# Graph network layer, 8 cores: normalisation chain moved to GpSimd and ScalarE, transposed input copied whole first, first L transpose split by VectorE, fewer filler matmuls

## The chip, the cores and the metric

The kernel runs on all 8 cores of one Trainium2 chip. Each core has TensorE (PE, matrix products), VectorE (DVE), ScalarE (ACT), GpSimd (POOL) and a queue that issues DMAs (SP). The metric is the device time in microseconds of the slowest core. The cores don't talk to each other: each takes two of the sixteen batches.

## The reference

```python
def _L0_gnn_ref(x, adj_mx, alpha_train, w, d, fc_in_w, fc_in_b, vt):
    x0 = x
    h = jnp.einsum('bnd,ed->bne', x, fc_in_w) + fc_in_b
    alph = jax.nn.sigmoid(alpha_train)[:, None]
    w_eff = w * jnp.clip(d, 0.0, 1.0) @ w.T
    dt = 1 / 8
    def euler_step(h, _):
        ax = jnp.einsum('nm,bmd->bnd', adj_mx, h)
        f = alph * 0.5 * (ax - h) + h @ w_eff - h + x0
        return (h + dt * f, None)
    h, _ = jax.lax.scan(euler_step, h, None, length=8)
    return h
h = jnp.maximum(_layernorm(x, axis=-1), 0.0)      # x: (16, 512, 128), adj: (512, 512)
out = x + _L0_gnn_ref(h, adj, ...)
```

## The kernel before

A step of the recurrence is linear, h becomes L h + h R' + const, with L a 512 x 512 node matrix (from the adjacency and the gate) and R a 128 x 128 feature matrix. The eight steps are therefore done as four giant steps with L squared; what the feature side contributes is gathered into coefficient matrices C (eight blocks of 128 columns, built from powers of R) and G (the bias). T = 4 tiles of 128 nodes, NB = 2 batches per core, D = 128 features.

All products are fp32 accurate: a matrix is split into a rounded "hi" part and the remainder "lo", and `product` does hi x hi, hi x lo, lo x hi (lines 319 to 321). So nearly each matrix passes three times over an engine: a hi copy on ScalarE, a lo subtraction on VectorE, then PE. The R powers, the transposes and the products of first_s and fr are plain fp32 matmuls.

There are no loops at run time. Each engine has a list written out by hand and runs it in order; semaphores tie the lists together. PE's list: 25 warm-up matmuls of zeros (line 460), the R powers with filler matmuls between them (462 to 467), the transposes of L column by column (`transpose_l`, 354) interleaved with the sums for L squared (`l2_high_part` 362, `l2_low_parts` 367 and 370), `fr` (340, the input matrix times the R powers), the transposes of the normalised input (`transpose_x0`, 383) between the last L squared products (`l2_last`, 376), `first_s` (403, which reads `x0T`, the transposed input), `make_z`, `make_g(1)`, `step(0)`, eight q products that read C and x0T (`make_q`, 422), and steps 1 to 3.

What feeds them around the change: VectorE builds L (`make_l`, 517; `first_row_of_l`, 528), the lo parts of L and of its transposes (`l_low`, `lt_low`), the statistics of x by bn_stats (545), a chain of eight tiny instructions on 128x8 tiles that turns them into mean and reciprocal standard deviation (676 to 693, with the square root on ScalarE, 291), `normed` for both batches (551, eight instructions), sums for C (`add_c`, 621), and at the end C_lo(1) (723) and the bias sums B (728). C_lo(0) is done by GpSimd (195), which does little else: the identity, the diagonal blocks (191) and xq (199). ScalarE takes the hi parts: `lt_high` 236, `l_high` 232, `x0T_high` 244, `x0_high` 240, and `x0T_whole` 256, which copies the transposed input itself, and only after VectorE has finished the lo part of the same PSUM bank.

Of the kernel before, what the change touches and what calls it, by code (L numbers as in the profile page):

```python
# [39 lines left out]
WARM_UP = 25  # L40
FILL_R = (5, 5, 8)
# [7 lines left out]
def build(nc, x0_rows, x1_rows, adj_column0, adj_row0, adj_shell1, adj_shell2, adj_shell3, columns, matrices, fc_b, out):  # L49
# [8 lines left out]
    with ExitStack() as ctx:  # L58
# [87 lines left out]
        C_chain, C_set, C_hi_set, C_even_lo_set, C_odd_lo_set = (  # L146
            sem(n) for n in ("C_chain", "C_set", "C_hi_set", "C_even_lo_set", "C_odd_lo_set"))
# [3 lines left out]
        ln_chain, std_set, normed_set, x0_hi_set, x0_lo_set = (  # L151
            sem(n) for n in ("ln_chain", "std_set", "normed_set", "x0_hi_set", "x0_lo_set"))
# [28 lines left out]
        def _(pool):  # L181
# [20 lines left out]
        def _(act):  # L202
# [302 lines left out]
        def _(dve):  # L505
# [280 lines left out]
```

## Time and profile before

| what | value |
|---|---|
| time, median of 3 runs | 72.69 us (72.63 to 72.78) |
| the profiled execution | 72.65 us |
| its span, slowest core (core 1) | 70.9 us; all cores 70.2 to 70.9 |
| PE busy | 65.7 us, 93% |
| PE weight loads busy | 56.4 us, 80% |
| VectorE busy | 52.6 us, 74% |
| ScalarE busy | 25.6 us, 36% |
| GpSimd busy | 7.1 us, 10% |

The profile is one execution, and times in it are counted from the first instruction of the core. Matmuls are pipelined, and their ends are modelled: a matmul is shown busy until its result is out, so a hole in PE's stream shows as idle only in so far as it is longer than this tail. Starts are measured; the distance from one start to the next is the better measure of what a matmul costs. The time outside the span, 72.65 - 70.9, is start and end of the program.

### The profile page before, as it was taken

The numbers are of one execution on the slowest core, as the hardware profiler recorded it, in microseconds if no ns is written. First come the engines' busy times: TensorE is split into PE (matmuls) and PEld (weight loads), VectorE is DVE, ScalarE is ACT, GpSimd is POOL, SyncE is SP. The second block draws the span as 40 slices with busy tenths as digits, with TensorE's granted clock in tenths as the row PEclk, the third lists the DMA queues.
The fourth block names the chain that finished last, engine by engine and source line by source line (L and its number), as shares of the span: only waits on it lengthen the run. The fifth ranks groups of instructions, "written<-read, shape, count | busy, mean of one in ns | idle before, by whom it ended". The sixth has DMA issues, their size and how long they took to land.

```text
span 70.9 us, 1138 instructions; the slowest of 8 cores (70.2 to 70.9 us)
## 1 busy us (share of the span) xinstructions
PE 65.7 (93%) x411; PEld 56.4 (80%) x411; DVE 52.6 (74%) x149; ACT 25.6 (36%) x60; POOL 7.1 (10%) x16
## 2 busy tenths in 40 slices
PE   4999999999999869999999999999999999999920
PEld 4987487888648458867999888888899999999910
DVE  1447998997799979999999998697882850870530
ACT  5741779943006385685143001021120620540000
POOL 5180000000000000000070004043040000000000
PEclk9999999999999999999999999999999999999998
DMA  0978940000000000000000000000000000000142
GB/s 1 192 178 250 266 150 0 0 9 0 5 0 0 0 0 5 0 0 0 0 9 0 0 0 0 0 0 0 0 0 0 0 9 0 0 0 0 55 168 73
DMA packets 2021, 2.43 MB, mean 34 GB/s; under 512 B 224, under 2 KB 1504, under 8 KB 2016
## 3 DMA queue, kind: packets, MB, share of 16 engines
q1 hardware_dynamic: 2016, 2.36, 11.9%
q8 instruction: 3, 0.05, 0.3%
q14 instruction: 2, 0.02, 0.1%
HBM read 1.84 MB, written 0.52 MB: 33 GB/s over the span
## 4 chain that ended last, share of the span: by engine, by line
PE 92%; issue 2%; DVE 1%
PE ps_acc L321 11%; PE ps_acc L320 11%; PE ps_acc L319 10%; PE ps_acc L325 5%; PE ps_tp L321 5%; PE ps_tp L319 5%; PE ps_tp L320 5%; PE ps_st L320 4%; PE ps_st L321 4%; PE ps_st L319 4%; PE ps_acc L362 4%; PE ps_acc L370 4%; PE ps_acc L367 4%; PE ps_tp L403 3%; PE ps_tp L330 3%; PE ps_st L354 2%
## 5 line engine op out<-in xcount | busy, mean ns | idle before, releaser
L265 ACT ACTIVATE S_hi<-S 128x256 fp32r<-128x256 f32 x12 | 5.0, 418 | 19.5 <-DVE S L597 19.5
L321 PE MATMUL ps_acc<-S_hi,L2T_lo 128*128 128x256 f32 x32 | 8.9, 280 | 0.0
L320 PE MATMUL ps_acc<-S_lo,L2T_hi 128*128 128x256 f32 x32 | 8.9, 279 | 0.0
L319 PE MATMUL ps_acc<-S_hi,L2T_hi 128*128 128x256 f32 x32 | 8.9, 279 | 0.0
L621 DVE SCALAR_TENSOR_TENSOR C<-R,C 128x128 f32<-128x128 f32 x25 | 7.1, 324 | 0.3
L507 DVE TENSOR_TENSOR S_lo<-S,S_hi 128x256 fp32r<-128x256 f32 (+1 forms) x14 | 7.0, 506 | 0.3 <-ACT S_hi L265 0.3
L320 PEld LDWEIGHTS ps_acc<-S_lo,L2T_hi 128*128 128x128 f32 x32 | 6.0, 188 | 0.0
L319 PEld LDWEIGHTS ps_acc<-S_hi,L2T_hi 128*128 128x128 f32 x32 | 6.0, 187 | 0.0
L321 PEld LDWEIGHTS ps_acc<-S_hi,L2T_lo 128*128 128x128 f32 x32 | 6.0, 188 | 0.0
L325 PE MATMUL ps_acc<-warm 128*128 128x128 bf16 x43 | 4.7, 288 | 1.0 <-DVE warm L639 1.0
L325 PEld LDWEIGHTS ps_acc<-warm 128*128 128x128 bf16 x43 | 4.3, 137 | 1.3 <-DVE warm L639 1.0
L597 DVE TENSOR_TENSOR S<-ps_acc,q 128x256 f32<-128x256 f32 x6 | 2.5, 425 | 2.7 <-PE ps_acc L321 2.5
L195 POOL TENSOR_TENSOR C_lo<-C,C_hi 128x512 fp32r<-128x512 f32 x1 | 1.4, 1425 | 30.8 <-ACT C_hi L308 30.8
L321 PE MATMUL ps_tp<-S_hi,L2T_lo 128*128 128x256 f32 x16 | 4.5, 280 | 0.0
L321 PE MATMUL ps_st<-S_hi,L2T_lo 128*128 128x256 f32 x16 | 4.5, 280 | 0.0
L320 PE MATMUL ps_st<-S_lo,L2T_hi 128*128 128x256 f32 x16 | 4.5, 280 | 0.0
L319 PE MATMUL ps_st<-S_hi,L2T_hi 128*128 128x256 f32 x16 | 4.5, 279 | 0.0
L319 PE MATMUL ps_tp<-S_hi,L2T_hi 128*128 128x256 f32 x16 | 4.5, 279 | 0.0
L320 PE MATMUL ps_tp<-S_lo,L2T_hi 128*128 128x256 f32 x16 | 4.5, 279 | 0.0
L199 POOL TENSOR_TENSOR xq<-q,xs 128x256 f32<-128x256 f32 x4 | 3.0, 743 | 12.1 <-DVE q L587 12.1
L362 PE MATMUL ps_acc<-LT_hi,L_hi 128*128 128x512 f32 x12 | 3.6, 422 | 0.0
L587 DVE TENSOR_TENSOR q<-ps_acc,B 128x512 f32<-128x512 f32 x4 | 2.8, 688 | 1.1 <-PE ps_acc L321 1.0
(145 smaller groups left out, 165.2 us busy)
## 6 DMA issues: line engine op xcount, KB each, us to landing
xs<-x_rows SPq DMA_DIRECT2D x2, 256.0 KB, 6.2
out<-y SPq DMA_DIRECT2D x4, 128.0 KB, 2.1
adj_sb<-adj_shell SPq DMA_DIRECT2D x1, 320.0 KB, 5.4
adj_sb<-adj_column SPq DMA_DIRECT2D x1, 256.0 KB, 3.9
adj_sb<-adj_row SPq DMA_DIRECT2D x1, 192.0 KB, 3.9
adj_sb<-adj_shell SPq DMA_DIRECT2D x1, 192.0 KB, 6.2
mats<-matrices SPq DMA_DIRECT2D x1, 128.0 KB, 6.2
cols<-columns SPq DMA_DIRECT2D x1, 67.0 KB, 1.8
```

The source lines that it names most:

```text
L199: nc.gpsimd.tensor_tensor(xq[:, t], q[:, t, :, GIANT - 1, :], xs[:, :, t, :], ALU.add).then_inc(xq_set, 1)
L265: nc.scalar.activation(S_hi[(s + 1) % 2][:, t], S[:, t], ACT.Copy).then_inc(S_hi_set, 1)
L319: nc.tensor.matmul(o, a[0], b[0], start=start, stop=False)
L320: nc.tensor.matmul(o, a[0], b[1], start=False, stop=False)
L321: return nc.tensor.matmul(o, a[1], b[0], start=False, stop=stop)
L325: nc.tensor.matmul(ps_acc[T - 1][:, 0:P], warm[:], warm[:], start=True, stop=True)
L362: nc.tensor.matmul(ps_acc[m][:], L_hi[:, k, m, :], LT_hi[:, k, :], start=(k == 0), stop=False)
L367: nc.tensor.matmul(ps_acc[m][:], L_hi[:, k, m, :], LT_lo[:, k, :], start=False, stop=False)
L370: nc.tensor.matmul(ps_acc[m][:], L_lo[:, k, m, :], LT_hi[:, k, :], start=False, stop=False)
L507: return nc.vector.tensor_tensor(lo, full, hi.bitcast(F32), ALU.subtract)
L587: nc.vector.tensor_tensor(q[:, t, b].rearrange("p j d -> p (j d)"), ps_q[n % 4][:], B[:, t], ALU.add).then_inc(q_set, 1)
L621: nc.vector.scalar_tensor_tensor(c_k, matrix, factor, so_far, ALU.mult, ALU.add).then_inc(C_chain, 1)
```

## The change

The chain of small instructions goes from VectorE to GpSimd, in twelve instructions (GpSimd has a negated mean in addition), and only the reciprocal stays on VectorE. ScalarE centres batch 1 (four instructions) ahead of `lt_high(3)` and scales it behind it; VectorE normalises batch 0 alone. `x0T` is copied whole, with the Relu, as the first thing ScalarE does with each PSUM bank, and its hi and lo parts are taken from that copy. `LT_hi(0)` is made by VectorE, the R copy of blocks 3 and 4 by ScalarE. `C_lo(0)` goes from GpSimd to VectorE. The warm-up has 22 matmuls for 25, the filler groups 4, 4, 4 for 5, 5, 8.

```diff
-WARM_UP = 25
-FILL_R = (5, 5, 8)
+WARM_UP = 22
+FILL_R = (4, 4, 4)
...
(gpsimd)
-            pool.wait_ge(C_hi_set, 1)
-            nc.gpsimd.tensor_tensor(C_lo[:, 0], C[:, 0], C_hi[:, 0].bitcast(F32), ALU.subtract).then_inc(C_even_lo_set, 1)
+            pool.wait_ge(ln_chain, 1)
+            nc.gpsimd.tensor_tensor(halves[:], stats[:, :, 1:3], stats[:, :, 4:6], ALU.add)
+            nc.gpsimd.tensor_tensor(apart[:], stats[:, :, 1], stats[:, :, 4], ALU.subtract).then_inc(ln_chain, 1)
...
+            pool.wait_ge(ln_chain, 5)
+            nc.gpsimd.tensor_scalar(var_eps[:], apart_sq[:], 1.0 / D, EPS, ALU.mult, ALU.add).then_inc(ln_chain, 1)
+            pool.wait_ge(ln_chain, 7)
+            nc.gpsimd.tensor_tensor(newton[:], var_eps[:], rstd0[:], ALU.mult).then_inc(ln_chain, 1)
...
+            pool.wait_ge(ln_chain, 10)
+            nc.gpsimd.tensor_tensor(rstd[:], newton[:], rstd0[:], ALU.mult).then_inc(ln_chain, 1)
(scalar)
             def x0T_high(b):
-                act.wait_ge(x0T_done, b + 1)
-                nc.scalar.activation(x0T_hi[:, b], ps_x0T[b][:], ACT.Relu).then_inc(x0T_hi_set, 1)
+                act.wait_ge(x0T_set, b + 1)
+                nc.scalar.activation(x0T_hi[:, b], x0T[:, b], ACT.Copy).then_inc(x0T_hi_set, 1)
...
             def x0T_whole(b):
-                act.wait_ge(x0T_lo_set, b + 1)
+                act.wait_ge(x0T_done, b + 1)
                 nc.scalar.activation(x0T[:, b], ps_x0T[b][:], ACT.Relu).then_inc(x0T_set, 1)
...
             l_column(0)
-            lt_high(0)
+            act.wait_ge(R_done, 3)
+            nc.scalar.activation(R[:, 3:5, :], ps_tp[1][:, 0:2 * P], ACT.Copy).then_inc(R_set, 1)
             l_high(0)
...
-            act.wait_ge(ln_chain, 5)
+            act.wait_ge(ln_chain, 6)
             nc.scalar.activation(std[:], var_eps[:], ACT.Sqrt).then_inc(std_set, 1)
+            for t in range(T):
+                nc.scalar.activation(centered[:, t, :], xs[:, 1, t, :], ACT.Identity,
+                                     bias=minus_mean[:, T + t:T + t + 1]).then_inc(centered_set, 1)
             lt_high(3)
+            for t in range(T):
+                act.wait_ge(centered_set, t + 1)
+                if t == 0:
+                    act.wait_ge(ln_chain, 11)
+                ins = nc.scalar.activation(normed[:, 1, t, :], centered[:, t, :], ACT.Copy, scale=rstd[:, T + t:T + t + 1])
+            ins.then_inc(normed1_set, 1)
+            x0T_whole(0)
             x0T_high(0)
+            x0T_whole(1)
+            x0T_high(1)
             x0_high(0)
-            x0T_whole(0)
-            x0T_high(1)
             x0_high(1)
-            x0T_whole(1)
(vector)
             make_l(0)
-            powers_of_r(3, 3, 4)
             first_row_of_l()
+            dve.wait_ge(LT_done, 1)
+            nc.vector.tensor_scalar(LT_hi[:, 0, :], ps_st[0][:], 1.0, None, ALU.mult).then_inc(LT_hi_set, 1)
+            lt_low(0)
+            make_l(1)
+            l_low(0)
             dve.wait_ge(dt_ident_set, 1)
             dve.wait_ge(R_set, 2)
             add_c(in_turn(r_terms(0, 2), r_terms(1, 1)))
-            make_l(1)
-            lt_low(0)
-            l_low(0)
...
             dve.wait_ge(std_set, 1)
             nc.vector.reciprocal(rstd0[:], std[:]).then_inc(ln_chain, 1)
...
             lt_low(3)
             l_low(3)
+            dve.wait_ge(ln_chain, 11)
             normalize(0)
-            normalize(1)
             add_fr(0)
             add_fr(1)
             x0T_low(0)
+            x0T_low(1)
             x0_low(0)
-            x0T_low(1)
             x0_low(1)
...
             c_whole(1)
+            dve.wait_ge(C_hi_set, 1)
+            lo_part(C_lo[:, 0], C[:, 0], C_hi[:, 0]).then_inc(C_lo_set, 1)
             z_low(1)
```

## Rows read from the trace of the kernel before

**Rows 1.** Page, part 4: the chain that ended last, by engine.
```profile
PE 92%; issue 2%; DVE 1%
```

**Rows 2.** Spans of the cores: core, span, mean granted TensorE clock.
```profile
core 0: 70.8 us, clock 1.000
```

**Rows 3.** Timeline of PE, core 1, head: start, duration of group, engine, line, operation.
```profile
1.01 2.85 PE L325 MATMUL ps_acc<-warm 128*128 128x128 bf16 x25 [1.01 <-DVE warm L639]
3.65 0.74 PE L462 MATMUL ps_tp<-cols,wTd 128*128 128x128 f32 x2
...
4.77 0.80 PE L330 MATMUL ps_tp<-R 128*128 128x128 f32 x2
...
5.95 0.70 PE L330 MATMUL ps_tp<-R 128*128 128x256 f32 x2
6.49 0.61 PE L325 MATMUL ps_acc<-warm 128*128 128x128 bf16 x8
6.93 0.61 PE L354 MATMUL ps_st<-ident,L 128*128 128x128 f32 x4
7.38 1.02 PE L330 MATMUL ps_tp<-R 128*128 128x512 f32 x2
```

**Rows 4.** Timeline of PE on core 0, the last group of fillers.
```profile
6.95 0.61 PE L325 MATMUL ps_acc<-warm 128*128 128x128 bf16 x8
```

**Rows 5.** Timeline of PE, core 1, from 18.7 us, and the first q product.
```profile
18.72 1.88 PE L340 MATMUL ps_tp<-R,mats 128*128 128x512 f32 x4
20.61 0.66 PE L383 MATMUL ps_st<-ident,normed 128*128 128x128 f32 x4
...
24.09 0.39 PE L321 MATMUL ps_acc<-LT_hi,L_lo 128*128 128x512 f32 x1
24.83 1.13 PE L403 MATMUL ps_tp<-mats,x0T 128*128 128x128 f32 x8 [0.35 <-issue]
26.67 1.13 PE L403 MATMUL ps_tp<-mats,x0T 128*128 128x128 f32 x8 [0.71 <-issue]
27.55 0.48 PE L319 MATMUL ps_st<-LT_hi,x_hi 128*128 128x512 f32 x1
...
39.74 0.40 PE L319 MATMUL ps_tp<-C_hi,x0T_hi 128*128 128x512 f32 x1
```

**Rows 6.** Timeline of ScalarE, core 1: copies with a scale, and the second x0T copy.
```profile
11.63 0.40 ACT L215 ACTIVATE L<-adj_sb,gate 128x128 f32<-128x128 f32 x1
11.92 0.40 ACT L221 ACTIVATE L<-adj_sb,gate 128x128 f32<-128x128 f32 x1
...
25.97 0.60 ACT L256 ACTIVATE x0T<-ps_st 128x512 f32<-128x512 f32 x1 [0.24 <-DVE x0T_lo L510]
```

**Rows 7.** Timeline of VectorE, core 1.
```profile
2.74 0.29 DVE L645 TENSOR_SCALAR wTd<-cols,d_clip 128x128 f32<-128x128 f32 x1
...
12.76 0.86 DVE L545 BATCH_NORM_STATS2 stats<-xs 128x6 f32<-128x128 f32 x4
...
15.91 0.17 DVE L676 TENSOR_TENSOR halves<-stats 128x16 f32<-128x16 f32 x1
...
18.24 0.69 DVE L507 TENSOR_TENSOR LT_lo<-ps_st,LT_hi 128x512 fp32r<-128x512 f32 x1 [0.32 <-DVE rstd L693]
...
19.45 2.13 DVE L551 TENSOR_SCALAR normed<-xs,mean,rstd 128x128 f32<-128x128 f32 x8
...
36.18 1.27 DVE L621 SCALAR_TENSOR_TENSOR C<-R,C 128x128 f32<-128x128 f32 x1
...
38.60 0.69 DVE L507 TENSOR_TENSOR C_lo<-C,C_hi 128x512 fp32r<-128x512 f32 x1
```

**Rows 8.** Timeline of GpSimd, core 1.
```profile
35.87 1.43 POOL L195 TENSOR_TENSOR C_lo<-C,C_hi 128x512 fp32r<-128x512 f32 x1 [30.80 <-ACT C_hi L308]
```

**Rows 9.** GpSimd by line and form: count | busy us, mean ns | idle before.
```profile
L191 POOL TENSOR_TENSOR diag_blocks<-ident,diag 128x128 f32<-128x128 f32 x4 | 1.5, 399 | 1.5 <-DVE diag L651 1.5
L195 POOL TENSOR_TENSOR C_lo<-C,C_hi 128x512 fp32r<-128x512 f32 x1 | 1.4, 1425 | 30.8 <-ACT C_hi L308 30.8
```

**Rows 10.** Line 621, VectorE: count, minimum/median/maximum in ns, first and last start.
```profile
L621 DVE SCALAR_TENSOR_TENSOR C<-R,C x25: 277/283/1272, 7.8 to 37.5; 128x128 f32<-128x128 f32 x25
```

More of the change, by code:

```diff
@@ L108, in build @@
         mean, var_eps, std, rstd0, newton, rstd = (sb(n, [P, NT]) for n in ("mean", "var_eps", "std", "rstd0", "newton", "rstd"))
+        minus_mean, centered = sb("minus_mean", [P, NT]), sb("centered", [P, T, D])
         normed = sb("normed", [P, NB, T, D])
@@ L145, in build @@
             sem(n) for n in ("d_set", "wTd_set", "R_done", "R_set", "FR_done", "FR_used"))
[L146 to L147 removed]
+        C_chain, C_set, C_hi_set, C_lo_set = (sem(n) for n in ("C_chain", "C_set", "C_hi_set", "C_lo_set"))
         ones_square_set, b_square_set, G_done, G_set, B_set = (
             sem(n) for n in ("ones_square_set", "b_square_set", "G_done", "G_set", "B_set"))
[L151 to L152 removed]
+        ln_chain, std_set, centered_set, normed1_set, x0_hi_set, x0_lo_set = (
+            sem(n) for n in ("ln_chain", "std_set", "centered_set", "normed1_set", "x0_hi_set", "x0_lo_set"))
+        normed_sets = [sem("normed0_set"), normed1_set]
         x0T_done, x0T_set, x0T_hi_set, x0T_lo_set = (sem(n) for n in ("x0T_done", "x0T_set", "x0T_hi_set", "x0T_lo_set"))
@@ L192, in _ @@
                                         ALU.mult).then_inc(diag_set, 1)
-            pool.wait_ge(C_hi_set, 1)
-            nc.gpsimd.tensor_tensor(C_lo[:, 0], C[:, 0], C_hi[:, 0].bitcast(F32), ALU.subtract).then_inc(C_even_lo_set, 1)
+            pool.wait_ge(ln_chain, 1)
+            nc.gpsimd.tensor_tensor(halves[:], stats[:, :, 1:3], stats[:, :, 4:6], ALU.add)
+            nc.gpsimd.tensor_tensor(apart[:], stats[:, :, 1], stats[:, :, 4], ALU.subtract).then_inc(ln_chain, 1)
+            pool.wait_ge(ln_chain, 2)
+            nc.gpsimd.tensor_scalar(mean[:], halves[:, :, 0], 0.5, None, ALU.mult)
+            nc.gpsimd.tensor_tensor(apart_sq[:], apart[:], apart[:], ALU.mult).then_inc(ln_chain, 1)
+            pool.wait_ge(ln_chain, 3)
+            nc.gpsimd.tensor_scalar(apart_sq[:], apart_sq[:], D / 4.0, None, ALU.mult)
+            nc.gpsimd.tensor_scalar(minus_mean[:], mean[:], -1.0, None, ALU.mult).then_inc(ln_chain, 1)
+            pool.wait_ge(ln_chain, 4)
+            nc.gpsimd.tensor_tensor(apart_sq[:], apart_sq[:], halves[:, :, 1], ALU.add).then_inc(ln_chain, 1)
+            pool.wait_ge(ln_chain, 5)
+            nc.gpsimd.tensor_scalar(var_eps[:], apart_sq[:], 1.0 / D, EPS, ALU.mult, ALU.add).then_inc(ln_chain, 1)
+            pool.wait_ge(ln_chain, 7)
+            nc.gpsimd.tensor_tensor(newton[:], var_eps[:], rstd0[:], ALU.mult).then_inc(ln_chain, 1)
+            pool.wait_ge(ln_chain, 8)
+            nc.gpsimd.tensor_tensor(newton[:], newton[:], rstd0[:], ALU.mult).then_inc(ln_chain, 1)
+            pool.wait_ge(ln_chain, 9)
+            nc.gpsimd.tensor_scalar(newton[:], newton[:], -0.5, 1.5, ALU.mult, ALU.add).then_inc(ln_chain, 1)
+            pool.wait_ge(ln_chain, 10)
+            nc.gpsimd.tensor_tensor(rstd[:], newton[:], rstd0[:], ALU.mult).then_inc(ln_chain, 1)
             for t in range(T):
@@ L560, in x0T_low @@
                 dve.wait_ge(x0T_hi_set, b + 1)
-                relu_lo(x0T_lo[:, b], ps_x0T[b][:], x0T_hi[:, b]).then_inc(x0T_lo_set, 1)
+                lo_part(x0T_lo[:, b], x0T[:, b], x0T_hi[:, b]).then_inc(x0T_lo_set, 1)
             def l2_low(m):
@@ L719, in _ @@
             c_whole(1)
+            dve.wait_ge(C_hi_set, 1)
+            lo_part(C_lo[:, 0], C[:, 0], C_hi[:, 0]).then_inc(C_lo_set, 1)
             z_low(1)
             dve.wait_ge(C_hi_set, 2)
-            lo_part(C_lo[:, 1], C[:, 1], C_hi[:, 1]).then_inc(C_odd_lo_set, 1)
+            lo_part(C_lo[:, 1], C[:, 1], C_hi[:, 1]).then_inc(C_lo_set, 1)
             dve.wait_ge(G_set, 2)
```

28 lines of the change are left out of this document (5 added, 23 removed).

## The prediction

> **What bounds the kernel now.** I read the page first, then the cores, then the PE timeline for holes, and last the engines that feed it. The chain that ended last is 92% PE [rows 1]; the reader is to see that only what shortens PE's stream, or fills a hole in it, is worth anything. Core 0 is as slow as core 1, the page's, within 0.1 us [rows 2]. The filler matmuls tell which clock level PE is at, since the page shows the granted clock full throughout: 25 of them take from 1.01 to 3.65 us, 0.106 us for 128 columns, the 1.2 GHz level; eight at 6.49 us take 0.44 us, 0.055 each, the 2.4 GHz level [rows 3]. On core 1 the rise falls between these; on core 0 it comes just before the last eight fillers, which start there at 6.95 us and not 6.49 [rows 4]. From then on both cores run the same rigid stream.
>
> Holes in that stream [rows 5]: (a) four L340 matmuls start at 18.72 us; such a group of four takes 1.88 us where two take 1.02 [rows 3], so one takes 0.43, and the x0 transposes could start at 20.44, but start at 20.61, just after the fourth of the eight `normed` instructions (19.45 + 4 x 0.27 = 20.5, by 2.13 us for eight [rows 7]): 0.17 us. (b) The last L321 of l2_last starts at 24.09; its pitch is 0.23, so L403 could start at 24.32 and starts at 24.83: 0.51 us. (c) The first eight L403 take 26.67 - 24.83 = 1.84 us, the second eight 27.55 - 26.67 = 0.88: 0.96 us lost, of which some 0.07 may be the change of weights; I take 0.89. Both L403 groups wait for `x0T`, which ScalarE copies last, after VectorE has finished x0T_lo (the second copy 25.97 + 0.60 = 26.57, PE at 26.67 [rows 6]). The record shows as idle only 0.35 + 0.71 = 1.06 us [rows 5], because it draws out the end of each matmul; that is the lower bound of (b) + (c), and 1.40 is my value.
>
> **The change, part by part.**
>
> *Fillers.* Three warm-ups less: 3 x 0.106 = 0.32 us, and wTd, which the first R product waits for, is written by 2.74 + 0.29 = 3.03 us [rows 7], before the new 3.33. The one less in each of the first two groups is worth 0: the second R product starts 1.12 us and the third 1.18 us after the one before [rows 3], the time of product, VectorE's copy and semaphores; fewer fillers only leave PE idle. In the last group 8 become 4: 4 x 0.055 = 0.22. Core 1 thus gains 0.54. On core 0 the clock still rises at about 6.9 us, so the four now run partly at the low level and I give it 0.38. Is L(0) there in time? Its third copy now goes to ScalarE, some 0.4 us after the third product; VectorE does the three instructions of make_l(0), some 0.2 us each in a row, right behind its second R copy; the product that waits for that copy moves from 5.95 to 5.63, so make_l(0) ends near 6.2, and PE wants it at 6.93 - 0.54 = 6.39. Cover 0.15 us; if it is gone, the loss is what exceeds it.
>
> *LT_hi(0) on VectorE.* It reads 512 columns of PSUM; the same size takes 0.69 us, 0.60 in a row [rows 7]. It starts when the transposes are over, 7.0 us, and is done at 7.7; PE needs it after two R and two G products, 7.38 + 4 x 0.43 - 0.54 = 8.6. Hidden. VectorE gives up one 0.42 us copy of R, so it is some 0.2 us fuller in this stretch, but the PE lead lets the second batch's statistics end at about 13.3 us (now 13.62 [rows 7]).
>
> *Chain on GpSimd.* VectorE loses 15.91 to 18.24 us, 2.33 us with its waits, except the reciprocal [rows 7]. GpSimd does eight small instructions in five dependent stages, then four more behind the reciprocal. The trace has no such small arithmetic on GpSimd. Below: the line through 0.40 us (128 columns) and 1.43 us (512) [rows 9] leaves 0.06 + 0.0027 per column, 0.08 us for eight columns. Above: 0.40, the 128-column multiplication itself. I take 0.10 and 0.10 for the step from one stage to the next, nearer to the line because the work is so small: 8 x 0.10 + 5 x 0.10 = 1.3 us, var_eps at 14.7. The upper bound is 8 x 0.40 + 0.5 = 3.7 us, 17.1.
>
> Those rows speak of 128 columns and more. [...]
>
> *ScalarE.* Behind the square root come four centering instructions at a pitch of 0.29 us (11.63 to 11.92 [rows 6]): 1.2 us, queued ahead of lt_high(3). So: root 14.9, centered 16.2, LT_hi(3) 16.8, LT_lo(3) and L_lo(3) 1.2 us to 18.0, normalize(0) 4 x 0.27 to 19.1. PE wants it at 20.44 - 0.54 = 19.9: slack 0.8 us, so hole (a) closes, 0.17. GpSimd's second part, 4 x 0.2, ends near 16.5, behind VectorE's reciprocal at 15.7, and is wanted at 18.0. ScalarE's four scalings of batch 1, 1.2 us, end near 18.3 and are wanted by the second x0 transposes, 20.61 + 0.44 + 3 x 0.23 - 0.71 = 21.0. VectorE drops normalize(1), 1.07 us. Identity is a function that this trace doesn't show; Copy and Relu run behind the square-root table without a load, and I cost it like them. By the Trainium skill (ScalarE: Activation LUTs, Table sets: the hidden batching unit) it is in every table set, so no load would come.
>
> *x0T first.* The transposes now end near 20.6, so ScalarE has x0T(0) at 21.2, x0T_hi(0) at 21.8, x0T(1) at 22.4, then x0T_hi(1), x0_hi(0), x0_hi(1), each 0.60 alone [rows 6] and a little less in a row: 24.0. PE asks for x0T(0) at 24.32 - 0.71 = 23.6 and for the second at 24.5: both there, the holes (b) and (c) close, 1.40. What is late next? make_z(0) wants x0_lo(0) at 25.4; it is ready at 24.3. VectorE itself is ahead of today by 1.5 us when it reaches l2_low(0), PE by 2.1. From there VectorE's margins shrink by 0.6.
>
> *C_lo on VectorE.* Adds 0.60 us between c_whole(1) and z_low(1). But today one addition into C takes 1.27 us and not the median 0.28 [rows 10], because GpSimd's C_lo (35.87, 1.43 us) runs and the addition ends only 0.15 us after it [rows 7, 8]: 0.98 goes with it, net -0.4, and the 0.1 wait for C_hi(1) too. C_lo(1) ends at 39.29 today and PE passes that point at 39.74 [rows 5, 7]; new 39.29 - 1.5 - 0.5 = 37.3 against 39.74 - 2.1 = 37.6. Hidden by 0.3 us.
>
> That GpSimd holds VectorE back is what the Trainium skill says too (GPSIMD Engine Reference, 8 Key points: both share SBUF interfaces, and VectorE instructions with two SBUF inputs contend). By it the small GpSimd instructions also delay the C additions near 14 us; VectorE has over 0.5 us to spare there while it waits for LT_hi(3), so the sum would not change.
>
> **The sum.** Core 1: 0.54 + 0.17 + 1.40 = 2.11, span 70.9 to 68.8. Core 0: 0.38 + 0.17 + 1.40 = 1.95, 70.8 to 68.9. The slowest loses 2.0 us. The profiled execution took 72.65 us, 1.75 more than its span, and that part stays; its time is within 0.04 of the median 72.69. 72.65 - 1.95 = 70.7 us.
>
> **Rivals.** (1) *GpSimd late.* At 0.40 us an instruction the chain is 2.4 us longer than I take, 1.6 beyond the slack: 72.3. In between, at 0.25, the chain is 1.2 longer, 0.4 beyond: 71.1. For it: no small arithmetic is in the trace. Against it: the line. (2) *VectorE is the bound at make_q or at z_low(0).* Its margins there are 0.3 us from terms of some 0.1 each; if additions are held back or the copies come later, 0.3 to 0.7 us returns: 71.0 to 71.4. (3) *The waits don't go:* something else than x0T holds L403 (fr's additions, which release ps_tp). Eight of them at 0.2 us behind `normed` (19.45 + 2.13) end at 23.2 today, before both L403 groups; if they bound, only the head and (a), 0.71, would be left: 72.0. (4) *Slower: the clock.* With fewer fillers PE idles 0.1 to 0.2 us ahead of two R products. If on one core the rise then comes only behind make_g(0), transposes 0.44, R products 0.86 and G products 0.86, 2.16 us of work at half speed, cost 2.16 more: 72.65 - 1.95 + 2.16 = 72.9. It decides from 1.95 us of such work on. Against it: the new holes sum to 0.3 us, and on core 1 the third R product stands 1.18 us behind the second already today, with the copy as its pace, and the rise comes all the same.
>
> **How the numbers follow.** Forecast 0.66, 70.7 us, own range 70.4 to 71.0 (stalls at 1.06 to 1.47, head 0.1 either way). Rival 1: 0.14, mostly at its lower end, one part in seven of it within 0.2%. Rival 2: 0.11. Rival 3: 0.04. Rival 4: 0.05, of which 0.01 within 0.2%. A measurement of this kernel can tell about 0.2%, 0.15 us, from no change. Faster 0.93, same 0.03, slower 0.04. The range takes in rival 2 and the lower part of rival 1 and leaves out the rest: 70.4 to 71.5.
>
> **What would show it.** The L403 groups with no idle before them and 0.9 us apart; the x0 transposes right behind L340; the first L transposes near 6.4 us on a core like 1; GpSimd's twelve small instructions at about 0.1 us, and normed(0) before 19.9; no C addition over 0.4 us; q products without a wait for C_lo. I am wrong if GpSimd's first part takes over 2.1 us, if an idle stretch opens at step 0 or ahead of the q products, or if the fillers are still at 0.106 us a piece when the transposes begin.

## The result, and the profile after

Twenty runs of each kernel gave a median of 72.50 us for the changed one (71.45 to 79.09) against 72.68 us before (72.44 to 72.80). The forecast was 70.7. The twenty runs fall apart into three kinds: ten lie at 71.45 to 72.18 with all cores alike, nine at 72.82 to 73.33 with one or two cores 1.2 to 2.0 us longer than the median of their siblings, and one at 79.09, with a whole die at a lower granted clock, which is left out. The ratio of the first ten, called undisturbed below, to the kernel before is 0.988 (95% interval 0.986 to 0.990), 0.9 us less than before. So two questions stand: why 0.9 us and not 2, and why nine of twenty runs lose even that.

The profiled execution took 73.29 us and belongs to the second kind. The spans of its cores, and the page (of core 3, its slowest), whose chain of waits answers to [rows 1]:

```profile
core 1: 69.9 us, clock 1.000
...
core 3: 71.5 us, clock 1.000
...
core 6: 71.4 us, clock 1.000
```

```profile
## 4 chain that ended last, share of the span: by engine, by line
PE 81%; DVE 7%; ACT 3%; POOL 3%; issue 2%
```

Six cores take 69.2 to 70.1 us, cores 3 and 6 take 71.5 and 71.4. The chain is no longer PE alone: VectorE, ScalarE and GpSimd, of which the page before lists only VectorE, with 1%, have 13% of it, although the change meant to take holes out of PE's stream. I compare core 1 with core 1, as in the prediction. The timeline of PE on core 1 (start, duration, engine, line, operation; line numbers are 30 higher than before):

```profile
1.01 2.53 PE L355 MATMUL ps_acc<-warm 128*128 128x128 bf16 x22 [1.01 <-DVE warm L669]
3.38 0.79 PE L492 MATMUL ps_tp<-cols,wTd 128*128 128x128 f32 x2
...
6.83 0.63 PE L384 MATMUL ps_st<-ident,L 128*128 128x128 f32 x4 [0.17 <-issue]
...
18.64 1.88 PE L370 MATMUL ps_tp<-R,mats 128*128 128x512 f32 x4
20.88 0.66 PE L413 MATMUL ps_st<-ident,normed 128*128 128x128 f32 x4 [0.36 <-DVE normed L580]
...
24.59 1.95 PE L433 MATMUL ps_tp<-mats,x0T 128*128 128x128 f32 x16
26.29 0.48 PE L349 MATMUL ps_st<-LT_hi,x_hi 128*128 128x512 f32 x1
```

Against [rows 3] and [rows 5]: the L transposes start 0.10 us sooner, not 0.54 (6.93, now 6.83); on core 0, where 0.38 was forecast, 0.59 (7.40, now 6.81). Hole (a) has grown: from the first R and mats product to the x0 transposes 1.89 us before, 2.24 now, and 1.71 in a kernel below where nothing is late; so it was 0.18 and is 0.53. Holes (b) and (c) are gone: sixteen L433 in one row, 1.70 us to make_z in place of 2.73, and 3.71 from the x0 transposes to them in place of 4.22. From step 0 on, where nothing was forecast, time is lost. The starts of the first product of each stage, by the timelines of PE, as medians over the eight cores of each profiled execution (us between the starts):

| stretch | before | after | forecast change | measured |
|---|---|---|---|---|
| start to L transposes | 6.87 | 6.82 | -0.54 (core 1) | -0.05 |
| to R and mats products | 11.79 | 11.86 | 0 | +0.07 |
| to x0 transposes (hole a) | 1.90 | 2.16 | -0.17 | +0.26 |
| to first_s (hole b) | 4.22 | 3.72 | -0.51 | -0.50 |
| to make_z (hole c) | 2.73 | 1.70 | -0.89 | -1.03 |
| to step 0 | 6.54 | 6.54 | 0 | 0 |
| step 0 | 5.65 | 5.75 | 0 | +0.10 |
| q products | 10.91 | 11.20 | 0 | +0.29 |
| remaining steps, to PE's end | 17.12 | 17.44 | 0 | +0.32 |

The last three rows, +0.71 us, are the same on every core within 0.03 us, the two long ones among them. Nothing waits there: PE has no hole, it is slower product by product. Three starts on core 2 (first q product, first product of the next step, last product):

```profile
37.90 0.40 PE L349 MATMUL ps_tp<-C_hi,x0T_hi 128*128 128x512 f32 x1
...
49.10 0.28 PE L349 MATMUL ps_tp<-S_hi,L2T_hi 128*128 128x256 f32 x1
...
66.26 0.28 PE L351 MATMUL ps_acc<-S_hi,L2T_lo 128*128 128x256 f32 x1
```

(66.26 - 49.10) us over 143 products of 256 columns is 120.0 ns from one to the next; in the kernel before it is 117.8. The q products, of 512 columns, go at 233.3 ns in place of 226.7.

Hole (a) is explained by its feeders. GpSimd, core 1, the chain that moved there:

```profile
13.94 0.22 POOL L196 TENSOR_TENSOR halves<-stats 128x16 f32<-128x16 f32 x1 [8.56 <-DVE stats L574]
14.12 0.33 POOL L197 TENSOR_TENSOR apart<-stats 128x8 f32<-128x8 f32 x1
...
15.69 0.60 POOL L205 TENSOR_TENSOR apart_sq<-apart_sq,halves 128x8 f32<-128x8 f32 x1
16.38 0.20 POOL L207 TENSOR_SCALAR var_eps<-apart_sq 128x8 f32<-128x8 f32 x1
...
18.00 0.20 POOL L215 TENSOR_TENSOR rstd<-newton,rstd 128x8 f32<-128x8 f32 x1
```

ScalarE, core 1, what stands behind var_eps, and VectorE, core 1:

```profile
16.61 0.21 ACT L312 ACTIVATE std<-var_eps 128x8 f32<-128x8 f32 x1 [1.79 <-POOL var_eps L207]
16.73 1.27 ACT L314 ACTIVATE centered<-xs,minus_mean 128x128 f32<-128x128 f32 x4
17.90 0.58 ACT L256 ACTIVATE LT_hi<-ps_st 128x512 fp32r<-128x512 f32 x1
```

```profile
15.55 0.68 DVE L536 TENSOR_TENSOR L_lo<-L,L_hi 128x512 fp32r<-128x512 f32 x1
...
18.51 0.69 DVE L536 TENSOR_TENSOR LT_lo<-ps_st,LT_hi 128x512 fp32r<-128x512 f32 x1 [1.45 <-ACT LT_hi L256]
19.11 0.68 DVE L536 TENSOR_TENSOR L_lo<-L,L_hi 128x512 fp32r<-128x512 f32 x1
19.71 1.11 DVE L580 TENSOR_SCALAR normed<-xs,mean,rstd 128x128 f32<-128x128 f32 x4
...
34.63 1.54 DVE L651 SCALAR_TENSOR_TENSOR C<-R,C 128x128 f32<-128x128 f32 x6
...
37.42 0.68 DVE L536 TENSOR_TENSOR C_lo<-C,C_hi 128x512 fp32r<-128x512 f32 x1
```

The chain's first part takes 16.58 - 13.94 = 2.64 us. Behind it wait, in a line, std, four centering instructions and LT_hi(3) on ScalarE; VectorE sits idle 1.45 us for that LT_hi(3), and normalize(0), last in the line, is late for PE. The one instruction of 0.60 us runs while VectorE's L_lo(2) does (15.55 to 16.23), its likes take 0.20 to 0.33; it is 0.60 or 0.61 us on all eight cores. Of C, six additions take 1.54 us without an outlier, and the last C_lo ends at 38.10, ahead of the q products at 38.58.

Why cores 3 and 6 are long shows in the head. PE on core 3:

```profile
4.09 0.63 PE L355 MATMUL ps_acc<-warm 128*128 128x128 bf16 x4
4.69 0.80 PE L360 MATMUL ps_tp<-R 128*128 128x128 f32 x2
...
8.16 1.91 PE L360 MATMUL ps_tp<-R 128*128 128x512 f32 x2
9.87 1.28 PE L442 MATMUL ps_tp<-R,b_square 128*128 128x512 f32 x2
```

Two R products of 512 columns take 1.91 us where they took 1.02 in [rows 3]: PE is at 1.2 GHz still, and only goes to 2.4 GHz at 10.4 us (10.2 on core 6, 4.4 to 6.6 on the others; before, 3.9 to 6.9 on all eight). What PE did before: four fillers from 4.09 at 0.106 us end at 4.51, and the next product starts at 4.69, idle 0.18 us, and again so after the next group. Four other cores, at 1.2 GHz then as well, have idle stretches of this size too, so these alone don't say which core has the late rise. From the L transposes to the R and mats products core 3 needs 13.29 us, the undisturbed ones 11.86.

### The profile page after: what moved, and what is told of

Same layout as the page of the kernel before. It is cut to its first block, busy times and chain, and to the rows that moved or that the text cites. A ratio compares the mean times of both kernels' runs of the same rounds, so it can differ in the third digit from the quotient of the medians.

```text
span 71.5 us, 1129 instructions; the slowest of 8 cores (69.2 to 71.5 us)
## 1 busy us (share of the span) xinstructions
PE 67.8 (95%) x402; PEld 57.5 (80%) x402; DVE 50.1 (70%) x137; ACT 27.8 (39%) x68; POOL 8.7 (12%) x27
## 4 chain that ended last, share of the span: by engine, by line
PE 81%; DVE 7%; ACT 3%; POOL 3%; issue 2%
PE ps_acc L351 11%; PE ps_acc L349 11%; PE ps_acc L350 11%; PE ps_acc L355 5%; PE ps_tp L351 5%; PE ps_tp L350 5%; PE ps_tp L349 5%; PE ps_tp L360 5%; PE ps_st L351 4%; PE ps_st L349 4%; PE ps_st L350 4%; PE ps_tp L433 2%; PE ps_st L384 2%; DVE L_lo L536 2%; ACT centered L314 2%
## 5 line engine op out<-in xcount | busy, mean ns | idle before, releaser
L651 DVE SCALAR_TENSOR_TENSOR C<-R,C 128x128 f32<-128x128 f32 x25 | 6.1, 285 | 0.3
L355 PEld LDWEIGHTS ps_acc<-warm 128*128 128x128 bf16 x34 | 3.8, 150 | 1.5 <-DVE warm L669 1.0
L536 DVE TENSOR_TENSOR LT_lo<-ps_st,LT_hi 128x512 fp32r<-128x512 f32 x4 | 2.8, 690 | 2.1 <-ACT LT_hi L256 2.1
L360 PE MATMUL ps_tp<-R 128*128 128x128 f32 (+2 forms) x6 | 3.9, 759 | 0.0
```

What stands on the lines that cost most here:

```text
L355: nc.tensor.matmul(ps_acc[T - 1][:, 0:P], warm[:], warm[:], start=True, stop=True)
L360: nc.tensor.matmul(ps_tp[1][:, 0:(hi + 1 - lo) * P], R[:, by, :], R[:, lo:hi + 1, :], start=True, stop=True).then_inc(R_done, 1)
L536: return nc.vector.tensor_tensor(lo, full, hi.bitcast(F32), ALU.subtract)
L651: nc.vector.scalar_tensor_tensor(c_k, matrix, factor, so_far, ALU.mult, ALU.add).then_inc(C_chain, 1)
```

## Experiments

Every time is a median of all runs, every ratio compares runs without a long core with the kernel before on the same chip; 0.001 of ratio is 0.07 us.

### The place of the operands

The change allocates minus_mean (32 bytes per partition) and centered (2048 bytes) ahead of normed, so that normed, x0, x0T, Z, S, q and all behind them stand 32 bytes further on modulo 128, where they began at multiples of 128 before. The excerpt of the diff ahead of the prediction leaves that line out. First the changed kernel with the two new tensors allocated last:

```diff
-        minus_mean, centered = sb("minus_mean", [P, NT]), sb("centered", [P, T, D])
         normed = sb("normed", [P, NB, T, D])
...
         y = sb("y", [P, T, NB, D])
+        minus_mean, centered = sb("minus_mean", [P, NT]), sb("centered", [P, T, D])
```

> The changed kernel with its two new SBUF tensors (minus_mean, 32 bytes per partition, and centered) allocated behind all others, so that normed, x0, x0T, Z, S, q and y lie at the addresses that they had before (multiples of 128 bytes, where the changed kernel has them 32 bytes beyond one). Theory A (addresses): PE's matmuls from step 0 on go back to their old pace, 117.8 ns for 256 columns and 227 ns for 512 instead of 120.0 and 233; the stretch from step 0 to the last matmul falls from 34.4 to 33.7 us on every core, and runs in which no core's clock rises late come down from 71.8 to 71.1 us. Rival B (the slower pace comes from what the engines do beside PE, the new order of VectorE, ScalarE and GpSimd): the pace stays at 120.0 and 233 and the time at 71.8. Late rises of the clock on single cores should be as frequent as in the changed kernel under both.

71.13 us (71.08 to 71.19), ratio 0.9796 [0.9778, 0.9813], against 0.988 for the change as it is. The same three starts on core 2:

```profile
37.83 0.40 PE L349 MATMUL ps_tp<-C_hi,x0T_hi 128*128 128x512 f32 x1
...
48.75 0.28 PE L349 MATMUL ps_tp<-S_hi,L2T_hi 128*128 128x256 f32 x1
...
65.60 0.28 PE L351 MATMUL ps_acc<-S_hi,L2T_lo 128*128 128x256 f32 x1
```

10.92 and 16.85 us in place of 11.20 and 17.16, with the same instructions in the same order. The reverse, the kernel before with an unused tile:

```diff
+        pad32 = sb("pad32", [P, NT])
         normed = sb("normed", [P, NB, T, D])
```

> The kernel before with one unused tensor of 32 bytes per partition ahead of normed, and nothing else. Theory A: every operand of PE from x0 on then starts 32 bytes off a multiple of 64, the pace of the matmuls from step 0 on goes from 117.8 and 227 ns to 120.0 and 233 ns, and the time from 72.7 to 73.4 us. Rival B: no change, 72.7 us.

73.33 us, ratio 1.010 [1.0079, 1.012]; its starts on core 2, 11.20 and 17.16 us apart:

```profile
39.28 0.40 PE L320 MATMUL ps_tp<-C_hi,x0T_hi 128*128 128x512 f32 x1
...
50.48 0.28 PE L320 MATMUL ps_tp<-S_hi,L2T_hi 128*128 128x256 f32 x1
...
67.64 0.28 PE L322 MATMUL ps_acc<-S_hi,L2T_lo 128*128 128x256 f32 x1
```

32 unused bytes cost 0.7 us. Which relation of places matters? The next six runs move one group of tensors each, by unused tiles of the size named, as above. Two on the kernel before (64 bytes ahead of normed; 32 ahead of S only):

> The kernel before with one unused tile of 64 bytes per partition placed ahead of normed, so that normed, x0, x0T, Z, S and all behind them stand at 64 modulo 128 (32 in the run with 32 unused bytes, 0 in the kernel before), L, L2T and C where they were (64, 64 and 0). Theory G1, only an offset of 32 is slow: step pace 117.8 ns and q pace 226.7 ns as before, time 72.65. Theory G2, what counts is that the two operands of a product differ in their offset modulo 128 for the steps (L2T and S: 64 and 0 fast, 64 and 32 slow, 0 and 0 slow): now 64 and 64, the same offset, so the steps go at 120.0 ns and the q products, 64 and 0 now, could go either way: 73.0 to 73.3.

> The kernel before with 32 unused bytes per partition placed ahead of S only: x0T stays at a multiple of 128, S, q, xq and y move by 32. If each group of products takes its pace from its own operand: steps, which stream S, at 120.0 ns (117.8 before), q products, which read x0T, at 226.7 ns as before; the steps make some 0.3 to 0.5 of the 0.68 us, so 73.0 to 73.2. If the offset of x0T was what slowed everything: 72.65, no change.

One on the changed kernel with its new tensors last (64 bytes ahead of L, 64 ahead of wTd, so that all operands stand at multiples of 128):

> The changed kernel with the new tensors last, and two unused tensors of 64 bytes put so that also L, LT, L2T and wTd begin at a multiple of 128 bytes; in all kernels so far they begin 64 bytes beyond one. Theory A2 (an operand off a multiple of 128 bytes costs PE 6 ns in 512 columns): make_z, whose moving operand is LT, goes from 233 to 227 ns a matmul and the sums for L squared to 227, together 0.3 to 0.4 us less, 70.8 us in undisturbed runs. Rival (only 32 bytes off matters): the pace stays, 71.1 us.

and three that try a rule in the difference of the two operands (64 bytes ahead of L2T and 192 behind it; 128 ahead of S; 192 ahead of x0 on the quickest arrangement, told below):

> The kernel before with 64 unused bytes per partition ahead of L2T_hi and 192 behind L2T_lo: L2T stands at 128 modulo 256 (64 before), all behind it where it was modulo 256, so S less L2T is 0 in place of 64. Theory H (moving operand less weights modulo 256: 0 to 64 quick, 96 to 224 slow): steps at 117.8 ns or quicker, q 226.7 ns, time 72.7 or less. Rival J (the steps want L2T at 64 modulo 128 with S at a multiple of 128): 120.0 ns, 73.1 to 73.3.

> The kernel before with 128 unused bytes per partition ahead of S: modulo 128 nothing changes, modulo 256 S less L2T goes from 64 to 192. Theory H: steps slow at 120.0 ns, q products quick at 226.7 ns, 73.1 to 73.4 as with 32 bytes ahead of S. Rival J (only offsets modulo 128 count): no change, 72.7.

> The quickest arrangement with fillers of 22 and 5,5,5 (70.86 in its own run, ratio 0.9726) with 192 unused bytes per partition ahead of x0_hi: moving operand less weights modulo 256 becomes 0 for make_z (192 before), 64 for the q products (0 before) and 0 for the steps (64 before). Theory H: q 226.7 ns, steps 117.8 ns or quicker, and make_z, 24 products of 512 columns for each batch part, quick too, 227 in place of 233 ns, so 0.1 to 0.3 us less: ratio 0.969 to 0.972. Rival J: the q products slow (233.3 ns) and the steps slow (120.0 ns), ratio 0.980 or more.

The offsets are modulo 128 bytes, by the sizes of the allocations in the code, each rounded up to 32 bytes (an assumption; the moves from kernel to kernel don't depend on it); the weights of a step product are L2T's and it streams S, those of the first q products are x0T's and they stream C. Ratios in brackets are of kernels with more of the change in them.

| kernel | L2T, S | ns per step product | x0T, C | ns per q product | ratio |
|---|---|---|---|---|---|
| before | 64, 0 | 117.8 | 0, 0 | 226.7 | 1 |
| 32 ahead of normed | 64, 32 | 120.0 | 32, 0 | 233.3 | 1.010 |
| 64 ahead of normed | 64, 64 | 118.6 or 120.0 | 64, 0 | 233.3 | 1.0073 [1.0047, 1.01] |
| 32 ahead of S | 64, 32 | 120.0 | 0, 0 | 226.7 | 1.0063 [1.0037, 1.0088] |
| L2T moved by 64 | 0, 0 | 120.0 | 0, 0 | 226.7 | 1.0058 [1.0035, 1.0082] |
| 128 ahead of S | 64, 0 | 113.3 or 117.8 | 0, 0 | 226.7 | 0.996 [0.9933, 0.9986] |
| all at 0 | 0, 0 | 120.0 | 0, 0 | 226.7 | (0.9868) |
| 192 ahead of x0 | 64, 64 | 120.0 | 64, 0 | 233.3 | (0.9796) |

The pace of each group of products changed with the places of its own two operands. In all these kernels the steps are at 117.8 ns or quicker only where S less L2T is 64 modulo 128, and the q products at 226.7 only where C less x0T is 0. Theory G1 (an offset of 32 alone) fell with the 64 bytes, theory A2 (all at multiples of 128) with the kernel that has them so, and theory H (a difference of 0 to 64 modulo 256 is quick) with the steps of all three of its runs; its forecast for make_z came, though: 227 to 230 ns a product in place of 233 under the 192 bytes, 0.12 us less. Rival J held with L2T moved and with the 192 bytes. With 128 bytes ahead of S it missed too: it priced them at nothing, and they gave 0.3 us, as step 0 goes at 113.3 ns on all eight cores. The starts on core 2 of that kernel:

```profile
39.62 0.39 PE L320 MATMUL ps_tp<-C_hi,x0T_hi 128*128 128x512 f32 x1
...
50.49 0.28 PE L320 MATMUL ps_tp<-S_hi,L2T_hi 128*128 128x256 f32 x1
...
66.77 0.28 PE L322 MATMUL ps_acc<-S_hi,L2T_lo 128*128 128x256 f32 x1
```

16.28 us for the last three steps on cores 0 and 2, 16.84 on the other six. Place alone doesn't set the pace, though. In the kernel with the x0T order alone (below), where every tile stands as before, core 0 has 129 ns from the seventh product of step 0 to the eighth and 113.3 from there to the step's end; cores 1 and 3 have 147 and 144 ns there and stay at 117.8. And at the same offsets modulo 128, (64, 64), the steps take 118.6 or 120.0 ns with 64 bytes ahead of normed and 120.0 with 192 ahead of x0. What the table shows is that a move of 32 or 64 bytes costs pace; one rule for both kinds of product, its cause, and why cores differ stay open.

### The normalisation chain

The changed kernel, new tensors last, with the chain on VectorE directly behind statistics(1), minus_mean in it, and the C additions of that place behind it:

```diff
-            pool.wait_ge(ln_chain, 1)
-            nc.gpsimd.tensor_tensor(halves[:], stats[:, :, 1:3], stats[:, :, 4:6], ALU.add)
...
-            add_c(r_terms(3, 4))
+            dve.wait_ge(ln_chain, 1)
+            nc.vector.tensor_tensor(halves[:], stats[:, :, 1:3], stats[:, :, 4:6], ALU.add)
...
+            nc.vector.tensor_scalar(minus_mean[:], halves[:, :, 0], -0.5, None, ALU.mult)
...
+            add_c(r_terms(3, 4))
```

> The changed kernel with the new tensors allocated last, and the chain of small instructions back on VectorE, directly behind the second batch's statistics, with the additions into C moved behind it. Theory E (GpSimd's first part takes 2.6 us instead of 1.3, so normed(0) comes 0.3 to 0.5 us late): var_eps comes near 14.9 us, ScalarE has its centering done before 16.5, the x0 transposes follow the fr products without idle time, and the median of undisturbed runs falls from 71.1 to 70.7 us. Rival F (something else holds the x0 transposes, such as LT_hi(3), which waits for its own transposes): they stay 0.3 to 0.5 us late, 71.1 us. Late rises on single cores stay.

70.63 us (70.60 to 70.97), ratio 0.9735 [0.9709, 0.9761], 0.44 us less than with the chain on GpSimd (0.9796). VectorE, ScalarE and PE on core 2:

```profile
13.49 0.17 DVE L682 TENSOR_TENSOR halves<-stats 128x16 f32<-128x16 f32 x1
...
14.13 0.17 DVE L689 SCALAR_TENSOR_TENSOR apart_sq<-apart_sq,halves 128x8 f32<-128x8 f32 x1
14.33 0.17 DVE L692 TENSOR_SCALAR var_eps<-apart_sq 128x8 f32<-128x8 f32 x1
```

```profile
14.53 0.21 ACT L290 ACTIVATE std<-var_eps 128x8 f32<-128x8 f32 x1 [0.19 <-DVE var_eps L692]
14.65 1.27 ACT L292 ACTIVATE centered<-xs,minus_mean 128x128 f32<-128x128 f32 x4
```

```profile
19.90 0.62 PE L391 MATMUL ps_st<-ident,normed 128*128 128x128 f32 x4
```

The first part takes 1.01 us in place of 2.64, and PE meets the x0 transposes without idle, 1.71 us behind the R and mats products on seven cores and 1.80 on one. So it was the slow chain on GpSimd that kept hole (a) open. Against the kernel before two things differ here, the chain's earlier place and ScalarE's share of batch 1; which of them closes the last 0.2 us is not separated.

A rest is left that none of the changes touches. Of the 64 cores in the eight profiled executions with the early chain, seven stand at 2.0 to 2.8 us; on five of these VectorE waits for x before its first statistics, as on core 1 of the kernel with the fillers 22 and 5,5,5 below (2.76 us):

```profile
11.23 0.87 DVE L552 BATCH_NORM_STATS2 stats<-xs 128x6 f32<-128x128 f32 x4 [0.52 <-DMA xs<-x_rows]
```

### The order of x0T, and C_lo

The kernel before with the x0T order alone: whole first, x0T_hi and x0T_lo from it, both wholes ahead of x0_hi; C_lo(0) stays on GpSimd.

```diff
-                act.wait_ge(x0T_done, b + 1)
-                nc.scalar.activation(x0T_hi[:, b], ps_x0T[b][:], ACT.Relu).then_inc(x0T_hi_set, 1)
+                act.wait_ge(x0T_set, b + 1)
+                nc.scalar.activation(x0T_hi[:, b], x0T[:, b], ACT.Copy).then_inc(x0T_hi_set, 1)
```

> The kernel before with the reordering of the x0T copies alone (whole copy first, hi and lo parts from it), in ScalarE's and VectorE's lists. My prediction's term: both waits of first_s go, 1.40 us (bounds 1.06 and 1.47), 72.65 to 71.25 us. Rival (the wait only moves to make_z or to VectorE's later work, since nothing else has been relieved here): 0.5 us or less, 72.1 us or more.

71.83 us, ratio 0.9886 [0.9863, 0.991]: 0.83 us and not 1.40. The holes close (4.22 to 3.71 and 2.73 to 1.70 us, 1.54 together), but 0.19 us comes back before step 0 and 0.36 at the q products. VectorE, GpSimd and PE on core 2:

```profile
34.62 2.52 DVE L621 SCALAR_TENSOR_TENSOR C<-R,C 128x128 f32<-128x128 f32 x6
...
37.96 0.69 DVE L507 TENSOR_TENSOR C_lo<-C,C_hi 128x512 fp32r<-128x512 f32 x1
```

```profile
35.24 1.43 POOL L195 TENSOR_TENSOR C_lo<-C,C_hi 128x512 fp32r<-128x512 f32 x1 [30.02 <-ACT C_hi L308]
```

```profile
38.31 0.28 PE L321 MATMUL ps_st<-S_hi,L2T_lo 128*128 128x256 f32 x1
38.76 0.47 PE L319 MATMUL ps_tp<-C_hi,x0T_hi 128*128 128x512 f32 x1 [0.17 <-issue]
```

Six additions take 2.52 us around GpSimd's subtraction, C_lo(1) ends at 38.65 and PE, which could have started near 38.4, starts at 38.76. That is rival 2 in a kernel that lacks the C_lo part. The counter-test gives C_lo(0) back to GpSimd in the arrangement with the early chain (fillers 22 and 5,5,8):

```diff
+            pool.wait_ge(C_hi_set, 1)
+            nc.gpsimd.tensor_tensor(C_lo[:, 0], C[:, 0], C_hi[:, 0].bitcast(F32), ALU.subtract).then_inc(C_even_lo_set, 1)
...
-            dve.wait_ge(C_hi_set, 1)
-            lo_part(C_lo[:, 0], C[:, 0], C_hi[:, 0]).then_inc(C_lo_set, 1)
```

> The quickest arrangement so far (new tensors last, normalisation chain on VectorE directly behind statistics(1), fillers 22 and 5,5,8), with C_lo of the even half given back to GpSimd. Theory F, GpSimd's subtraction and VectorE's additions for C hold each other up: one addition of C takes about 2.5 us in place of 1.5 summed, or the last C_lo comes 0.9 to 1.3 us later, and TensorE, which now reaches the q products some 2 us sooner than in the kernel before, waits for it: 71.2 to 71.9. Rival: moving C_lo to VectorE brought nothing by itself, since the slack ahead of make_q takes it up: 70.8.

71.24 us (70.92 to 73.15), ratio 0.976 [0.9727, 0.9792], against 70.79 and 0.9748 with it on VectorE, whose interval (0.9717 to 0.978) overlaps. The trace decides what the times leave unclear: step 0 to the q products takes 5.93 us on every core in place of 5.65, and again

```profile
34.05 2.52 DVE L633 SCALAR_TENSOR_TENSOR C<-R,C 128x128 f32<-128x128 f32 x6
...
37.39 0.69 DVE L518 TENSOR_TENSOR C_lo<-C,C_hi 128x512 fp32r<-128x512 f32 x1
```

So by the traces the C_lo part is worth 0.3 us, the low end of what was expected, and only once PE comes sooner; the medians of the time do not show it beyond their intervals.

### The fillers

The kernel before with the new counts, the changed kernel with the old ones, and the early chain with the old last groups:

```diff
-WARM_UP = 25
-FILL_R = (5, 5, 8)
+WARM_UP = 22
+FILL_R = (4, 4, 4)
```

> The kernel before with 22 and 4, 4, 4 fillers, nothing else changed. Theory C: some runs have one core 1.5 to 1.8 us longer, whose clock rises at about 10.2 us; the others gain 0.1 to 0.4 us at the head. By my prediction's head term alone every run gains 0.4 to 0.5 us, 72.2 us. Rival D: no such cores.

> The changed kernel with the old fillers, 25 and 5, 5, 8. Theory C (with fewer fillers PE stands idle ahead of the second and third R product and ahead of the first transposes, and on some cores the clock then rises 3.4 us later): no core rises later than 7 us, no run near 73.2 us, the median falls from 72.5 to about 72.1 to 72.3 us although the head is 0.1 to 0.5 us longer. Rival D (late rises have to do with something else in the change, such as GpSimd or the DMAs): single cores of 71.0 to 71.5 us stay in nearly half of the runs. For the time without late rises: if the head is bound by the landing of the first adjacency column and normed(0) by the GpSimd chain, as the profile of the changed kernel reads, it is as long as with few fillers, 71.8 us or up to 0.2 more; by my prediction's sum it is 0.5 longer.

> The kernel of e6 with 22 warm-ups but filler groups 5, 5, 8. Theory C (PE must not idle between the R products before its clock has risen): no run with a core 1.5 us longer; the warm-ups alone give their 0.3 us. Against e6's undisturbed runs: 0 to 0.2 us more. If late rises stay, the warm-ups matter and not the groups between the products.

> The same arrangement with fillers of 22 and 5,5,5 (5,5,8 in the run beside which it stands, 70.79). Each of the last group's three products left out was 0.07 to 0.11 us of TensorE's time behind its sources; if they delayed the transposes, 70.5 to 70.65; if the adjacency column, which lands on its own time, sets them, 70.79 again. If an idle stretch of that size is enough to put off the clock's rise on a core, some runs stand at 71.8 or more.

The kernel before with few fillers: 72.64 us, of 12 runs seven at 72.21 to 72.66 and five at 73.80 to 74.34 with a long core; the ratio of the undisturbed ones is 0.998 [0.9966, 1.0], 0.1 us. The changed kernel with all fillers: 72.20 us (71.94 to 72.29), 0.9942 [0.9925, 0.9959], no long core in six runs, and a better median than the change's own 72.50. The early chain with 22 and 4,4,4, with 5,5,5 and with 5,5,8: 0.9735, 0.9726, 0.9748, all within each other's intervals. What fewer fillers win lies between nothing and 0.46 us (the changed kernel's 0.988 against 0.994); the kernel before gives 0.1.

What they risk, over the runs that were kept, is one or more cores over 1.1 us longer than their siblings' median: this came with 22 and 4,4,4 fillers in 17 of 46 runs, with 22 and 5,5,5 or 5,5,8 in 6 of 36, with 25 and 5,5,8 in 5 of 176. It is a chance in each run and not a property of a core: in the changed kernel's nine such runs it hit seven of the eight cores. That the clock is the reason is seen on the four long cores in kept traces, whose clock rose at 9.7 to 10.4 us; of the other runs only the spans are known.

### The best version

The early chain, new tensors last, C_lo on VectorE, with 128 or 384 unused bytes ahead of S, and then with the fillers of the kernel before:

> The quickest arrangement with fillers of 22 and 5,5,5 (ratio 0.9726) with 128 unused bytes per partition ahead of S. Theory K (the steps want S less L2T at 64 modulo 128, and with 192 modulo 256 are quicker still in part): step 0 at 113.3 ns, 48 products, 0.21 us less; later steps at 113.3 or 117.8 ns by core, up to 144 x 4.4 ns = 0.64 us more; 70.2 to 70.7, ratio 0.964 to 0.971. Rival: 113.3 ns came by chance in one profiled execution: 70.86, ratio 0.9726, steps 117.8 ns.

> The same with 384 unused bytes ahead of S, so that S less L2T is 192 modulo 256 as with 128 bytes, but another value modulo 512 (448 in place of 192). Theory K: as with 128 bytes, ratio 0.964 to 0.971. If offsets modulo 512 count: steps at 117.8 or 120.0 ns, ratio 0.9726 to 0.980.

> The arrangement with 384 unused bytes ahead of S and with the fillers of the kernel before, 25 and 5,5,8, in place of 22 and 5,5,5. Theory C (fewer fillers win little at the head and make a late rise of the clock on some core likely): no core over 1.1 us longer than its siblings in any run, median 70.7 to 71.1, the undisturbed runs 0.1 to 0.4 us longer than with few fillers (70.4 to 70.9). Rival: late cores come with this arrangement whatever the fillers: again one core 1.5 us late in one run out of four, runs at 72 or more.

70.95 us (70.56 to 72.11, two of six runs with a long core), ratio 0.9716 [0.968, 0.9752]; 70.79 us (70.42 to 72.25, one of six), 0.9714 [0.9669, 0.9759]; and with all fillers 70.55 us (70.34 to 70.79, none of six), 0.9713 [0.9674, 0.9753]. Step 0 takes 5.45 us on five, six and six of the eight cores, 5.66 on the rest: the quick pace goes with the place of S, but not on every core, and the later steps keep 117.8 ns here. The gain over 0.9726 without it is not outside the intervals, and none of the three reaches the 0.964 to 0.971 that theory K expected. Nor do all fillers cost the 0.1 to 0.4 us that theory C expected. The last of the three has the lowest median of this study and no long core, 2.06 us under the 72.61 of the kernel before beside it and quicker than the change in every single run.

## Why the prediction was wrong

**Its mechanism of the gain held.** Holes (b) and (c) were x0T's order: sized 1.40, measured 1.53 (stretches 4.22 to 3.72 and 2.73 to 1.70). LT_hi(0) on VectorE is hidden, and Identity costs what the copies do (four in 1.27 us), with no table load between it and the square root (16.61, 16.73), as forecast. Of C, no addition is held up, and in the kernel with the x0T order alone, which lacks this part, 0.36 us returns at make_q.

**"From then on both cores run the same rigid stream": the failed step.** The sum had no term for the time from step 0 on. The stream was rigid in its order and not in its pace; the 2080 bytes of the new tensors, 32 beyond a multiple of 128, slow it by 0.71 us, and so do 32 unused bytes alone. Undone it gives 0.6 us (0.988 to 0.980), done to the kernel before it costs 0.7. No row of the trace before could have priced this, but the diff shows it: two tensors are allocated in the middle of the list, and the part-by-part walk passed over that line.

**"I take 0.10 and 0.10": mis-sized.** The line through 128 and 512 columns does not hold down to eight. An instruction takes 0.20 us alone and up to 0.33, and the step from one to the next that waits for it is 0.29 us (17.14 to 18.00 in three), in place of 0.20; the first part took 2.64 us and not 1.3, over the 2.1 that was named as the point of being wrong. This is rival 1, in its middle. Hole (a) grew to 0.53 us in place of closing (0.17), and the chain on VectorE returns 0.44 us in the median. Two instructions that don't wait for each other start 0.18 us apart (13.94, 14.12). GpSimd's own addition took 0.60 us and not 0.20 under VectorE's L_lo(2), while three C additions of VectorE under the chain took 0.94 us, as they do with no work on GpSimd beside them. With the Trainium skill (GPSIMD Engine Reference, 8 Key points), which says that the two share their SBUF interfaces, the trace agrees in the first; that the C additions would be delayed by it did not come.

**The head: mis-sized.** 0.54 and 0.38 us were forecast for cores 1 and 0; 0.10 and 0.59 came, and 0.17 in the median of the six cores that are not long (6.84, now 6.67). On core 1 the adjacency column, wanted by L(0), was there only at 5.99 us, where ScalarE started on it at 5.16 in the trace before; the cover of 0.15 us that was named for make_l(0) was gone, and PE shows 0.17 us idle there:

```profile
5.99 0.40 ACT L235 ACTIVATE L<-adj_sb,gate 128x128 f32<-128x128 f32 x1 [1.42 <-DMA adj_sb<-adj_column]
```

In the kernel before with few fillers the profiled execution has a median head of 6.39 against 6.87 us and took 72.21 us, but it is the fastest of its twelve runs; the undisturbed ones give 0.1 us. One execution doesn't size a head; why so little of it reaches the time stays open.

**Rival 4, given 0.05, came in nine of twenty runs**, at 72.8 to 73.3 us where it had been priced at 72.9. The mechanism was right. That the price met was luck: the late rise cost core 3 1.43 us between the L transposes and the R and mats products (13.29, not 11.86) where 2.16 was priced, on a time that was 1.1 us longer than forecast. The chance was wrong: I argued from one execution in which the rise had come on all cores, where the question was how often it does not over eight cores and many runs.

The terms close. Core 1's PE was to end 2.11 us sooner and ends 0.58 sooner (67.80, now 67.22): the head gave 0.44 less, the stretch behind it 0.02, hole (a) 0.52, the pace 0.68, and (b) and (c) 0.14 more; together 1.52 of the 1.53 us that are missing. With both cured, place and chain, the time is 70.63 us. That it meets the forecast's 70.7 is in part luck, as the head's term has not come in full.

## What to carry to other kernels

Read the allocation lines of a diff as part of the change: put new tensors behind the operands of the long matmul stretches, and compare the time from one product to the next in a stretch that the change doesn't touch before explaining anything else. Take a line down from large instructions as a lower bound for a small one, let the range reach up to the smallest of that engine that a trace shows, and count a dependent chain by its steps. The matmuls that only kept TensorE busy in the head were worth their 0.1 us here: judge such ones over many runs and all cores.

## What the runs showed of the hardware

- The time from one TensorE product to the next changed with the place of its operands in SBUF by 32, 64, 128 or 192 bytes: 113.3, 117.8, 118.6 or 120.0 ns for 256 columns and 226.7 or 233.3 ns for 512, on cores with a granted clock of 1.00. Once the pace changed from 118 to 113.3 ns within a step, with no tile moved.
- A GpSimd instruction on 8 columns takes 0.20 us, where 512 columns took 1.43 [rows 9] and 128 columns 0.40; a chain of dependent ones with VectorE idle advances by 0.29 us, VectorE's by 0.20 (13.94, 14.13 and 14.33 us with the early chain).
- A GpSimd addition of 128x8 took 0.60 us while VectorE subtracted 128x512, on all eight cores; its likes took 0.20 to 0.33.
- With fewer filler matmuls and idle stretches of 0.18 us between the first products, single cores kept TensorE at 1.2 GHz to 9.7 to 10.4 us, where the others went to 2.4 GHz by 7.1.
